# The score bias of a cross attention as one fp32r product of two rows, with two batches measured later

### What does this kernel compute?

```python
def _L0_xattn_ref(char_emb, subword_emb, ...):          # char_emb = layernorm(x), subword_emb = ctx
    Q_char = _linear(char_emb, Wq_c, bq_c)
    K_sub = _linear(subword_emb, Wk_s, bk_s)
    V_sub = _linear(subword_emb, Wv_s, bv_s)
    scores = jnp.einsum('bqh,bkh->bqk', Q_char, K_sub) * scale
    char2sub = jnp.einsum('bqk,bkh->bqh', jax.nn.softmax(scores, axis=-1), V_sub)
    ...                                                  # the same the other way: sub2char
    gate = jax.nn.sigmoid(jnp.einsum('blh,oh->blo', gate_in, Wg) + bg)
    return gate * char2sub + (1 - gate) * sub2char

x = x + jnp.tanh(g_xattn[0]) * _L0_xattn_ref(_layernorm(x, axis=-1), ctx_1024, ...)
x = x + jnp.tanh(g_ffn[0]) * _L0_ffn_ref(_layernorm(x, axis=-1), ...)
x = x + jnp.tanh(g_xattn[1]) * _L1_xattn_ref(_layernorm(x, axis=-1), ctx_1024, ...)
x = x + jnp.tanh(g_ffn[1]) * _L1_ffn_ref(_layernorm(x, axis=-1), ...)
```

### What was edited?

The bias is kept as two rows, its part rounded to fp32r and the rest. VectorE spreads the two rows of a batch over four tiles (`score_bias`), and TensorE multiplies them with two rows of ones in one fp32r product. `score_bias` of a later batch runs behind the scores of the one before. Batch 1 and 2 are measured in two halves where they were measured before; batches 3 and 4 are measured in the loop, in halves around the first maximum (`a_max`). In the loop VectorE normalises the next batch behind `a_sum(c - 1, 3)` and takes the second maximum behind `a_sum(c - 1, 0)`; ScalarE saves the pooled product behind `a_sum(c - 1, 3)`; TensorE turns the next batch one `a_sum` later. For the first batch TensorE's scores and pooling are split in two, with other products between. `kept_context` moves behind the experts.

```diff
-        c1row = place("weights", "score_bias_row", [1, BL])
-        oner = place("weights", "ones_row", [1, P])
+        c1rep = place("weights", "score_bias_repeated", [2, G * L], F32R)
+        oner = place("weights", "ones_rows", [2, P], F32R)
...
-            def a_scores(c):
-                bias = c1row[:, c * L:(c + 1) * L].unsqueeze(1).broadcast_to([1, G, L])
-                for q in range(2):
-                    if c:
-                        pe.wait_ge(p1t_v, 2 * c - 1 + q)
-                        pe.wait_ge(p1l_v, 2 * c - 1 + q)
-                    mm(ps[:, 4 + q, 0:G * L].rearrange("p (j c) -> p j c", j=G), oner[:], bias, start=True, stop=False)
...
+            def a_scores(c, q):
+                if q == 0:
+                    pe.wait_ge(bias_r, c + 1)
+                if c:
+                    pe.wait_ge(p1t_v, 2 * c - 1 + q)
+                    pe.wait_ge(p1l_v, 2 * c - 1 + q)
+                mm(ps[:, 4 + q, 0:G * L], oner[:], c1rep[:], start=True, stop=False)
...
         TensorE's list
-            a_scores(0)
+            a_scores(0, 0)
             values(2)
+            a_scores(0, 1)
             values(3)
...
-            a_pool(0)
-            for e in range(1, 5):
+            a_pool(0, 0)
+            expert(1)
+            a_pool(0, 1)
+            for e in range(2, 5):
                 expert(e)
...
                 a_sum(c - 1, 4)
+                a_sum(c - 1, 5)
                 if c < B - 1:
                     a_turn(c + 1, range(0, 4))
-                a_sum(c - 1, 5)
+                a_sum(c - 1, 6)
                 if c < B - 1:
                     a_turn(c + 1, range(4, JT))
-                a_sum(c - 1, 6)
                 a_sum(c - 1, 7)
...
         ScalarE's list, in the loop
                 a_sum(c - 1, 1)
+                a_exp(c, (4, 5))
                 a_probs_back_T(c)
-                a_exp(c, (4, 5))
                 a_sum(c - 1, 2)
                 a_exp(c, (6, 7))
+                a_sum(c - 1, 3)
                 a_pooled(c)
-                a_sum(c - 1, 3)
                 a_normalise_probs(c, 0)
+                a_sum(c - 1, 4)
                 a_sub2char(c)
-                a_sum(c - 1, 4)
+                a_sum(c - 1, 5)
                 if c < B - 1:
                     a_turn(c + 1, range(0, 4))
                 a_normalise_probs(c, 1)
-                a_sum(c - 1, 5)
+                a_sum(c - 1, 6)
                 if c < B - 1:
                     a_turn(c + 1, range(4, JT))
-                a_sum(c - 1, 6)
                 a_sum(c - 1, 7)
...
         VectorE: the bias, ahead of the first a_start
-                dve.tensor_scalar(c1row[:], ps[0:1, 7, 0:BL], SCALE, None, ALU.mult).then_inc(map_v, 1)
+                st.link(dve.tensor_scalar(c1f[:], ps[0:2, 7, 0:BL], SCALE, None, ALU.mult))
+                st.link(dve.tensor_copy(c1h[:], c1f[:]))
+                st.link(dve.tensor_tensor(c1f[:], c1f[:], c1h[:].bitcast(F32), ALU.subtract))
+                st.link(dve.tensor_scalar(c1row[:], c1h[:].bitcast(F32), ident[0:2, 0:1], None, ALU.mult))
+                st.link(dve.scalar_tensor_tensor(c1row[:], c1f[:], ident[0:2, 1:2], c1row[:], ALU.mult, ALU.add))
+                score_bias(0)
...
+            def score_bias(c):
+                if c:
+                    dve.wait_ge(s1b_ps, 2 * c)
+                dve.tensor_copy(c1rep[:].rearrange("p (j c) -> p j c", j=G),
+                                c1row[:, c * L:(c + 1) * L].unsqueeze(1).broadcast_to([2, G, L])).then_inc(bias_r, 1)
...
         VectorE's list
             expert(0)
-            kept_context()
-            batch_stats(1)
-            for e in range(1, 3):
-                expert(e)
-                batch_stats(e + 1)
-            for e in range(3, 5):
+            batch_stats(1, 0)
+            expert(1)
+            batch_stats(1, 1)
+            for e in range(2, 5):
                 expert(e)
...
             for c in range(1, B):
+                if c < B - 1:
+                    batch_stats(c + 1, 0)
                 a_max_back(c)
-                a_max(c)
+                a_max(c, 0)
+                if c < B - 1:
+                    batch_stats(c + 1, 1)
                 if c >= 2:
                     a_measure(c - 2, (6, 7))
                 a_sum(c - 1, 0)
+                a_max(c, 1)
+                if c < B - 1:
+                    score_bias(c + 1)
                 a_sums(c)
                 a_sum(c - 1, 1)
                 a_inverse(c, 0)
                 a_sum(c - 1, 2)
                 a_measure(c - 1, (0,))
                 a_inverse(c, 1)
+                a_sum(c - 1, 3)
+                a_measure(c - 1, (1,))
                 if c < B - 1:
                     a_start(c + 1)
-                a_sum(c - 1, 3)
-                a_measure(c - 1, (1,))
+                a_sum(c - 1, 4)
                 a_sub2char(c)
-                a_sum(c - 1, 4)
+                a_measure(c - 1, (2,))
                 a_sub2char_low(c)
-                a_measure(c - 1, (2,))
                 a_sum(c - 1, 5)
```

More of the change, by code:

```diff
@@ L67 @@
 XUPD_A = NT
-STATS_A = 2 * B + B
+STATS_A = 2 * B
 UP_A = 0
@@ L192, in program @@
         cursor["work"] += 2 * D * 4
+        c1f = place("work", "score_bias", [2, BL], at=cursor["work"] - 4 * D * 4)
+        c1h = place("work", "score_bias_high", [2, BL], F32R)
+        onef = place("work", "ones", [2, P])
+        cursor["work"] += 4 * D * 4 - 2 * 1248 - P * 4
         P2 = place("work", "probs_back", [L, S])
@@ L200, in program @@
         lgT = place("work", "logits_T", [E, GN])
+        c1row = place("work", "score_bias_rows", [2, BL], at=cursor["work"] - GN * 4)
+        cursor["work"] += GN * 4 - 1248
         lg = place("work", "logits", [P, G, 2 * E])
@@ L268, in program @@
         map_v = sem("score_maps_saved")
+        bias_r = sem("score_bias_repeated_ready")
         val_ps = sem("values_in_psum")
@@ L277, in program @@
         ex_l = sem("expert_low_saved")
+        stats_1 = sem("ln_stats_1_ready")
+        inv_1 = sem("ln_rstd_1_ready")
         stats = sem("ln_stats_ready")
@@ L480, in score_biases @@
                 for k in range(KC):
-                    last = mm(ps[0:1, 7, 0:BL], col("bq_c", k), KT[:, k, :], start=(k == 0), stop=(k == KC - 1))
+                    last = mm(ps[0:2, 7, 0:BL], col("bq_c", k).broadcast_to([P, 2]), KT[:, k, :],
+                              start=(k == 0), stop=(k == KC - 1))
                 last.then_inc(map_ps, 1)
@@ L541, in a_back_scores @@
                 if c == 0:
-                    pe.wait_ge(map_v, 6)
+                    pe.wait_ge(map_v, 5)
                 else:
@@ L549, in a_back_scores @@
                 last.then_inc(s2_ps, 1)
-            def a_scores(c):
-                bias = c1row[:, c * L:(c + 1) * L].unsqueeze(1).broadcast_to([1, G, L])
-                for q in range(2):
-                    if c:
-                        pe.wait_ge(p1t_v, 2 * c - 1 + q)
-                        pe.wait_ge(p1l_v, 2 * c - 1 + q)
-                    mm(ps[:, 4 + q, 0:G * L].rearrange("p (j c) -> p j c", j=G), oner[:], bias, start=True, stop=False)
[L558 to L563, removed]
+            def a_scores(c, q):
[5 more added lines that the diff above has]
+                mm(ps[:, 4 + q, 0:G * L], oner[:], c1rep[:], start=True, stop=False)
+                for i in range(G):
+                    j = q * G + i
+                    for k in range(KC):
+                        last = mm(ps[:, 4 + q, i * L:(i + 1) * L], xnT[:, k, j * P:(j + 1) * P],
+                                  A1[:, k, c * L:(c + 1) * L], start=False, stop=(i == G - 1 and k == KC - 1))
+                last.then_inc(s1b_ps, 1)
             def a_probs_back_T(c):
@@ L571, in a_probs_back_T, with a_pool @@
                         last.then_inc(p2t_ps, 1)
[L573 to L579, removed]
+            def a_pool(c, k):
+                for j in range(JT):
+                    if k == 0 and j % G == 0:
+                        pe.wait_ge(p2t_v, 2 * c + (j // G + 1))
+                    last = mm(ps[:, 6, k * L:(k + 1) * L], xn[:, j, k * P:(k + 1) * P], P2T[:, j, :],
+                              start=(j == 0), stop=(j == JT - 1))
                 last.then_inc(r2_ps, 1)
@@ L665, in _ @@
                 a_back_scores(c)
-                a_scores(c)
+                a_scores(c, 0)
+                a_scores(c, 1)
                 a_sum(c - 1, 0)
@@ L670, in _ @@
                 a_sum(c - 1, 2)
-                a_pool(c)
+                a_pool(c, 0)
+                a_pool(c, 1)
                 a_sum(c - 1, 3)
@@ L966, in a_pooled @@
             def a_pooled(c):
-                act.wait_ge(r2_ps, c + 1)
+                act.wait_ge(r2_ps, 2 * c + 2)
                 act.activation(t2T[:], ps[:, 6, 0:KC * L].rearrange("p (k c) -> p k c", k=KC), ACT.Copy
@@ L1235, in _ @@
             dve.memset(lowsum[:], 0.0).then_inc(xupc, 1)
-            dve.memset(oner[:], 1.0).then_inc(const_ready, 1)
```

(53 more changed lines are left out.)

### Where does the old version spend its time?

The page is one execution under the profiler, slowest core; times in us unless marked ns, Lnnn a source line. Parts: engine busy times, 40 slices in busy tenths (PEclk is TensorE's granted clock), DMA queues, the critical chain, the costliest instruction groups (busy, mean ns, idle before and its releaser), DMA issues.

```text
span 1149.1 us, 15052 instructions
## 1 busy us (share of the span) xinstructions
PE 1098.2 (96%) x5202; PEld 869.7 (76%) x5202; DVE 533.8 (46%) x1424; ACT 440.0 (38%) x825; POOL 121.2 (11%) x164
## 2 busy tenths in 40 slices
PE   7979989899999999899999999999999999999997
PEld 5757767677676777578888888888888888888886
DVE  6576666866677776541431521512512412412411
ACT  1334441124324243543443443533533533533532
POOL 0034452300000000300100100100100000000001
PEclk9889998999999999899999999999999999999999
DMA  9200000430010100300000000000000000000000
GB/s 347 90 1 1 1 1 1 200 130 0 0 37 1 37 1 1 146 1 1 19 1 1 18 0 0 18 0 0 18 0 0 18 0 0 18 0 1 19 1 20
DMA packets 5320, 33.01 MB, mean 29 GB/s; under 512 B 1182, under 2 KB 1438, under 8 KB 3224
## 3 DMA queue, kind: packets, MB, share of 16 engines
q1 hardware_dynamic: 4584, 29.41, 6.5%
q10 hardware_dynamic: 688, 3.01, 0.7%
HBM read 28.23 MB, written 4.19 MB: 28 GB/s over the span
## 4 chain that ended last, share of the span: by engine, by line
PE 86%; DVE 7%; ACT 3%; issue 2%; POOL 1%; DVEq 0%; DMA 0%; POOLq 0%; ACTq 0%
PE psum L825 55%; PE psum L721 12%; PE psum L740 2%; PE psum L461 2%; PE psum L561 1%; PE psum L547 1%; DVE x_residual L1504 1%; PE psum L748 1%; DVE ln_stats L1217 1%; PE psum L701 1%; PE psum L768 1%; PE psum L468 1%; PE psum L578 1%; PE psum L498 1%; DVE x_normalised L1228 1%
## 5 line engine op out<-in xcount | busy, mean ns | idle before, releaser
L825 PE MATMUL psum<-hidden_a_high,mlp_rest_rounded 128*128 128x512 f32 x512 | 199.8, 390 | 0.0
L825 PE MATMUL psum<-hidden_a_low,mlp_rest_rounded 128*128 128x512 f32 x512 | 199.3, 389 | 0.0
L825 PE MATMUL psum<-hidden_b_high,mlp_h_rounded 128*128 128x512 f32 x512 | 199.2, 389 | 0.0
L825 PE MATMUL psum<-hidden_b_low,mlp_h_rounded 128*128 128x512 f32 x512 | 199.2, 389 | 0.0
L1618 DVE TENSOR_TENSOR hidden_a_low<-hidden_a,hidden_a_high 128x512 fp32r<-128x512 f32 x128 | 88.1, 688 | 195.4 <-ACT hidden_a_high L1156 194.5
L1504 DVE SCALAR_TENSOR_TENSOR x_residual<-psum,expert_weight,x_residual 128x256 f32<-128x256 f32 (+1 forms) x256 | 108.5, 477 | 58.2 <-PE psum L721 56.9
L1618 DVE TENSOR_TENSOR hidden_b_low<-hidden_b,hidden_b_high 128x512 fp32r<-128x512 f32 x64 | 44.3, 693 | 180.1 <-ACT hidden_b_high L1156 178.7
L721 PE MATMUL psum<-expert_high,x_T_high 128*128 128x512 f32 x256 | 112.9, 441 | 3.5 <-DVE x_residual L1504 3.3
L825 PEld LDWEIGHTS psum<-hidden_a_high,mlp_rest_rounded 128*128 128x128 f32 x512 | 96.1, 188 | 21.5 <-DVE hidden_a_low L1618 1.5
L825 PEld LDWEIGHTS psum<-hidden_b_low,mlp_h_rounded 128*128 128x128 f32 x512 | 96.1, 188 | 19.9
L825 PEld LDWEIGHTS psum<-hidden_b_high,mlp_h_rounded 128*128 128x128 f32 x512 | 96.1, 188 | 19.9
(11 more groups left out here) (207 smaller groups left out, 1612.5 us busy)
## 6 DMA issues: line engine op xcount, KB each, us to landing
x_residual<-in_x SPq DMA_DIRECT2D x4, 1024.0 KB, 22.9
mlp_h_slice<-in_h SPq DMA_DIRECT2D x4, 1024.0 KB, 4.8
mlp_rest<-in_h SPq DMA_DIRECT2D x1, 4096.0 KB, 21.3
mlp_h<-in_h SPq DMA_DIRECT2D x1, 4096.0 KB, 12.1
out<-x_residual SPq DMA_DIRECT2D x8, 512.0 KB, 2.6
mlp_rest<-in_w SPq DMA_DIRECT2D x3, 1024.0 KB, 9.6
expert_in<-in_Wi SPq DMA_DIRECT2D x1, 2048.0 KB, 16.2
expert_out<-in_Wo SPq DMA_DIRECT2D x1, 2048.0 KB, 22.1
```

Source lines behind the costliest of these rows:

```text
L825: last = mm(o, a, b, start=(k == 0 and i == 0), stop=(k == n_k - 1 and i == len(parts) - 1))
```

### How long did it take before?

| what | value |
|---|---|
| median of three runs | 1147.27 us (1146.3 to 1150.27) |
| the profiled execution, its own time | 1150.87 us |
| its span from first to last instruction | 1149.1 us |
| TensorE matmul busy | 1098.2 us, 96% |
| VectorE busy | 533.8 us, 46% |
| ScalarE busy | 440.0 us, 38% |
| chain that ended last, share of TensorE | 86% |
| granted TensorE clock, mean | 0.981 |

### What did the forecast say?

The prediction took TensorE to set the time, busy for 27.15 of a batch's 29 us. Savings of 5.1 us less 1.3, 2.1 and 0.8 us gave about 1 us faster, 1146.2 us, range 1141.5 to 1149.5.

### What happened to the run time?

Run time went up by 0.6%.

The changed kernel takes 1153.9 us (median of 22 runs, 1151.2 to 1156.32); the kernel before, run beside it, 1146.22 us (22 runs, 1142.95 to 1166.72). The ratio is 1.006, with a 95% interval of 1.0046 to 1.0074: slower by 0.6%, about 7 us. The runs of the kernel before lie in two clusters, at 1143 to 1147 and at 1150 to 1152 us; its profiled execution (1150.87 us) is one of the upper cluster, so that the two traces, 1149.1 and 1153.3 us long, differ by less than the medians do.

A forecast was written before the change was run, and what follows sets the result against it.

The forecast's parts named there:

- the one on the turns: Loop: normalisings start later, ScalarE reaches transposed tiles later; TensorE's 1.35 us wait and its companion grow, 0.8 us over two batches.
- The pooled product's late save: Loop: pooled product saved only behind the tanh of a sum; TensorE waits about 0.7 us in three batches, 2.1 us.
- The bias product: Ahead of the score products: 0.71 us falls to about 0.15 us with four times fewer passes; eight give about 4.5 us.
- TensorE's wait of 0.65 us for VectorE among the expert products: Among the experts: this wait should go, since VectorE no longer measures two batches there; 0.65 us saved.
- The start: Before the first normalising: five linked steps and a copy add about 2 us on VectorE; about 1.3 us shows.
- Late measuring: On VectorE: the 4 us of added measuring per batch fit its idle time, so no cost was charged.
- The strongest way to the other side: Loop: later maximum and normalising put VectorE on the path, 1.5 us more each turn, 1150 us; slower by over 0.3%: 0.07.

### Why was the prediction wrong?

The prediction was 1146.2 us, about 1 us faster; measured were 1153.9 us against 1146.22 us, slower by 0.6%.

**The main cause** is VectorE's new order in the loop over batches 2 to 4: the next batch is normalised behind a sum that needs ScalarE's tanh, and sub2char is saved behind the next one. With these calls alone put back the kernel took 1146.61 us, 7.3 us less, and 0.9996 of the time before. In the changed kernel VectorE sat idle for 3.15 us while the pooling product was done, its sub2char came late, ScalarE waited 1.85 us for it and copied the turned tiles only then. TensorE waited 1.97 us in two batches, in place of 0.40 us, and 1.43 us for a sum in the last, in place of 0.27. After the first of these waits TensorE ran at half clock for about 6.8 us.

**The step that failed** is the one on the turns. It let the normalisings start later, saw that ScalarE's copies would come later while TensorE asks for them 1.2 us later, and charged the new order with 0.4 us of waiting in each of two batches, 0.8 us in all. Against the kernel before the wait grew by 0.62 us (1.35 to 1.97 us), which is not far off. But the gain from TensorE's later turns is hidden in that difference: with VectorE's old order and TensorE's new one the wait is 0.40 us, so VectorE's order costs 1.57 us in each of two batches. The step also left out the last batch, where nothing is normalised but the order of the sum and sub2char alone cost 1.17 us. And it left out the clock: nothing in the sum priced what a longer wait does to it, which in the trace is 2.9 us. The parts are 1.57 twice, 1.17 and 2.9 us, 7.2 us together. For the loop as a whole the prediction's terms (six bias products, the pooled waits, the turns) come to 0.5 us less time; the traces before and after show 5.05 us more, from 84.75 to 89.80 us.

**The pooled product's late save** was to make TensorE wait 0.7 us in three batches, 2.1 us. The size of the wait was right, 0.66 us each. Charging the save with it was wrong: with the save put back alone the kernel took 1153.61 us, not measurably less, since the wait before the turns took the time over (2.86 us in place of 1.97). Waits in a row on one engine can't be priced one by one when the end of the second is set by another engine's chain. The pooled wait and the growth before the turns come to 1.28 us a batch together, where the prediction had 1.1; that they come so close is in part luck, as it named the wrong edit for more than half of it.

**The bias product** was to shrink from 0.71 us to about 0.15 us, eight times, 4.5 us with rounding. It takes 0.33 us, so 8 times 0.38, 3.0 us: mis-sized by a third. The estimate took the pace inside a row of fp32r products. In the kernel before the first fp32r product of a sum takes 0.32 us to the next start and the one behind it 0.23 us; the bias product stands alone between fp32 products.

**TensorE's wait of 0.65 us for VectorE among the expert products** went, as predicted.

**The start**, priced at 1.3 us, was mis-sized. The steps ahead of the first normalising took 2.5 us where one of 0.47 us stood, as forecast, and TensorE's wait was 2.14 us. About 0.5 us of that comes from measuring the first batch in two halves (4.1 us in place of 3.6 from its first measurement to the score maps), which the prediction left out; the rest varies from one execution to the next (1.25 us with the bias change alone, where the first normalising began at the same 21.8 us but TensorE was done with its projection 0.9 us later). Half clock followed the wait. With these steps moved behind the normalising the kernel took 1150.44 us, 3.5 us less. With the loop's old order already back the same move gave 1.3 us by the medians (1146.75 to 1145.46 us) and 3.3 us by the ratios to the kernel before, so what the start costs is known only as 1 to 4 us. With the bias change alone in the kernel before, the time was 1145.88 us, a ratio of 0.9981 (0.9956 to 1.0006), so the cost of the steps can't exceed by much what the products save.

**Late measuring** was said to fit VectorE's idle time. VectorE had the time, but GpSimd's inverse deviations, 1.64 us for eight tiles, came to stand ahead of its updates of `x` in batch 3. With the old order of the loop on all engines TensorE's wait there was 2.33 us, against 1.35 us where all batches are measured early. With VectorE's order alone put back the wait was 0.40 us in both batches, with the same 1.64 us on GpSimd, so there it added nothing to the wait before the turns. No run undoes late measuring alone, and what it costs in the end stays open.

**The strongest way to the other side**, which the prediction named, was that the later maximum and normalising put VectorE on the path at each turn, 1.5 us each, 1150 us. That was the right mechanism, and for the normalising the size too: 1.57 us, against VectorE's old order. The later maximum has no part in it, as it stayed late in the run that took 1146.61 us. What it lacked is the clock and the last batch. It deserved far more than the 7% given to slower.

### What carries over to other kernels?

When work that needs only an early product is put behind work that needs a late one, the engine idles in between, and everything in its list moves by that idle time; look for calls ahead of which the wait now ends later, also on an engine that is busy for half of the span. Compare each wait with what it would be under the other parts of the change, not with what it was. Before counting a new wait, ask what ends the next wait on that engine: if another engine's chain does, taking the first away may give nothing.

### What did the runs show of the hardware?

The clock answered differently to like waits: after 1.97 us of waiting at 104 us half clock followed for about 6.8 us, after 1.97 us at 136.8 us in the same execution none. Nor does a fall need a wait just before it. In the profiled execution of the kernel before, TensorE's last wait at the start was 0.29 us long and ended at 23.24 us, and TensorE was busy for all of 28 to 34 us; then the clock was at the lower level:

```profile
34.00:38.00 4.00, 4.00 (x18) 3.75 (x18) 0.55 (x3) 0.00 (x0) 0.00 (x0) 0.50 0.26 109
```

Half clock removed at one place came back at another: with the start's wait cut and the loop's old order in both, the window from 20 to 30 us went from a granted clock of 0.66 to 1.00 and that from 160 to 180 us from 0.91 to 0.66, in one execution each. Single executions of one kernel, and single terms that hang on the clock, are therefore good to a few microseconds only.

Two rows of 308 columns as one fp32r product took 0.33 us to the next start, where the fp32 product of one row took 0.71 us, a factor of about two.
